# Gated linear attention: next block's q/k product and feature chain moved into the output stage, second layernorm's normalise moved to ScalarE, first x in four loads

### What does this kernel compute?

```python
x = L0_attn_hidden_states                                  # (1, 2048, 512)
x = x + _L0_attn_ref(_layernorm(x), Wq, Wk, Wog, Wig, g_weight)
x = x + _L0_ffn_ref(_layernorm(x), ...)                    # 16 experts, 2 of them for each token
x = x + _L1_attn_ref(_layernorm(x), ...)                   # linear attention
x = x + _L1_ffn_ref(_layernorm(x), ...)                    # selected tokens

def _L0_attn_ref(hidden_states, Wq, Wk, Wog, Wig, g_weight):   # key width K = 32
    q = silu(x @ Wq.T) * K ** -0.5
    k_sig = sigmoid(x @ Wk.T)
    gf = log_sigmoid(-k_sig)
    # S = exp(g_t)[:, None] * S + k_t[:, None] * v_t[None, :];  o_t = q_t @ S
    o = _gla(q, k_sig, x, gf)
    go = o @ Wog.T + x @ Wig.T
    rms = o * rsqrt(mean(o * o) + EPS) * g_weight
    return rms * go * sigmoid(go)
```

### What was edited?

The q/k product of block n+1 is issued on TensorE behind the first output projection of block n, its sigmoids on ScalarE behind the first gate's sigmoid, and its feature chain on VectorE between `post(n, 0)` and `post(n, 1)`; the normalise of block n+2 then stands at the end of block n. The normalise of the second layernorm becomes four ScalarE activations with scale and shift, the shift made on GpSimd in two small operations; for block n it is issued in block n+1, for the last block ahead of the copies of the turned rows. The first 512 rows of x come in four loads of 128 rows, with the constants split in two, and TensorE turns each of those tiles as it is normalised, where it waited for all four.

```diff
@@
 
 _AT = {}
 _n = 0
-for _name, _w in (("ident", P), ("causal", P), ("before", P), ("ones", P), ("own", 16), ("cq", 16), ("ck", 16), ("pre", 16),
+for _name, _w in (("ident", P), ("neghalf", NT), ("causal", P), ("before", P), ("ones", P), ("own", 16), ("cq", 16), ("ck", 16), ("pre", 16),
                   ("expert", NE), ("rank", NE), ("restart", NT * NE), ("decay", NT),
-                  ("neghalf", NT), ("addmask", 3 * P), ("earlier", P), ("slot", SEL),
+                  ("addmask", 3 * P), ("earlier", P), ("slot", SEL),
                   ("number", 2 * NT)):
     _AT[_name] = (_n, _n + _w)
     _n += _w
 NCONST = _n
+EARLY = P + NT
 SMALL = 256
 
 
@@
     tiny = Place(k.small, 0, SMALL)
-    stats2, mv2, rstd2, ve2 = tiny(BT, 6), tiny(BT, 2), tiny(BT), tiny(BT)
+    stats2, mv2, rstd2, ve2, shift2 = tiny(BT, 6), tiny(BT, 2), tiny(BT), tiny(BT), tiny(BT)
     assert put.at <= k.arena_size - KT * NE
     cq, ck, own, pre = c(k, "cq"), c(k, "ck"), c(k, "own"), c(k, "pre")
     q_rows, k_rows = slice(0, 2 * DK), slice(2 * DK, 4 * DK)
 
-    tasks = [("xT", 0, j) for j in range(KT)]
+    tasks = [("xT", 0, j) for j in range(KT)] + [("qk", 0)]
     for n in range(NB):
-        tasks += [("qk", n), ("AT", n), ("KST", n)]
+        tasks += [("AT", n), ("KST", n)]
         if n + 1 < NB:
             tasks += [("xT", n + 1, j) for j in range(KT)]
-        tasks += [("U", n)] + [("o", n, i) for i in range(BT)] + [("oT", n, i) for i in range(BT)]
+        tasks += [("U", n)] + [("o", n, i) for i in range(BT)] + [("oT", n, 0), ("oT", n, 1)]
+        if n + 1 < NB:
+            tasks.append(("qk", n + 1))
+        tasks += [("oT", n, 2), ("oT", n, 3)]
 
     tasks += [("x2T", n, j) for n in range(NB - 1) for j in range(KT)]
     ring = Ring(k.sem, "gla", [4, 5, 6, 7], tasks)
     x_in = [k.sem(f"x_in{n}") for n in range(NB)]
+    first_in = [k.sem(f"first_in{i}") for i in range(BT)]
     s = sems(k, "gla", """w_qk_in w_og_in w_ig_in gw_in ln_stats ln_rstd ln_out xnt_out decay_out qsig_out
              products prefixes k_scaled kd_out features qst_out att_out kst_out state_out o_out square_out rr_out ot_out go_full go_empty sg_out sg_used
-             og_out ln2_stats ln2_rstd ln2_out zero_out zeros_in""")
+             og_out ln2_stats ln2_rstd ln2_shift ln2_out first_out rest_in zero_out zeros_in""")
     dve_done, act_done, pool_done = k.chain["dve"], k.chain["act"], k.chain["pool"]
 
     def bank(task):
@@
 
         @block.sync
         def _(sp):
+            for i in range(BT):
+                sp.dma_start(rows[:, i, 0:D], io["x"][i * P:(i + 1) * P, :]).then_inc(first_in[i], 16)
+            sp.dma_start(k.con[:, EARLY:], io["consts"][:, EARLY:]).then_inc(s["rest_in"], 16)
             for n in range(NB):
-                x = io["x"].rearrange("(t p) d -> p t d", p=P)[:, n * BT:(n + 1) * BT, :]
-                sp.dma_start(rows[:, n * BT:(n + 1) * BT, 0:D], x).then_inc(x_in[n], 16)
-                if n == 0:
+                if n:
+                    x = io["x"].rearrange("(t p) d -> p t d", p=P)[:, n * BT:(n + 1) * BT, :]
+                    sp.dma_start(rows[:, n * BT:(n + 1) * BT, 0:D], x).then_inc(x_in[n], 16)
+                else:
                     sp.dma_start(w_qk, io["w_qk"]).then_inc(s["w_qk_in"], 16)
                     sp.dma_start(w_ig, io["w_ig"]).then_inc(s["w_ig_in"], 16)
                     sp.dma_start(w_og, io["w_og"]).then_inc(s["w_og_in"], 16)
@@
             def prefixes(n):
 
                 pool.wait_ge(s["products"], n + 1)
+                if n == 0:
+                    pool.wait_ge(s["rest_in"], 16)
                 if n:
                     pool.wait_ge(s["qst_out"], n)
                     pool.wait_ge(s["state_out"], n * BT + 1)
@@
 
                     pool.wait_ge(s["ln_out"], n)
                 rsqrt(rstd, ve, mv[:, :, 1], 1.0, s["ln_rstd"])
+            prefixes(0)
             for n in range(NB):
-                prefixes(n)
                 if n + 2 < NB:
                     pool.wait_ge(s["ln_stats"], n + 3)
                     rsqrt(rstd, ve, mv[:, :, 1], 1.0, s["ln_rstd"])
                 for i in range(BT):
                     pool.wait_ge(s["square_out"], n * BT + i + 1)
                     rsqrt(rr[:, i:i + 1], ms[:, i:i + 1], ss[:, i:i + 1], 1.0 / D, s["rr_out"])
+                if n + 1 < NB:
+                    prefixes(n + 1)
                 pool.wait_ge(s["ln2_stats"], n + 1)
+                if n:
+                    pool.wait_ge(s["ln2_out"], n)
                 rsqrt(rstd2, ve2, mv2[:, :, 1], 1.0, s["ln2_rstd"])
+                pool.wait_ge(s["ln2_rstd"], n + 1)
+                pool_done(pool, pool.tensor_tensor(shift2, mv2[:, :, 0], rstd2, ALU.mult))
+                pool.tensor_scalar(shift2, shift2, -1.0, None, ALU.mult).then_inc(s["ln2_shift"], 1)
 
         @block.scalar
         def _(act):
@@
                     act.activation(xnt[n % 2][:, j, :], bank(("xT", n, j)),
                                    ACT.Copy).then_inc(ring.empty(("xT", n, j)), 1)
 
-            act.dma_start(k.con[:, :], io["consts"]).then_inc(k.s_con, 16)
-            xt_out(0)
-            for n in range(NB):
+            act.dma_start(k.con[:, 0:EARLY], io["consts"][:, 0:EARLY]).then_inc(k.s_con, 16)
+            def sigmoids(n):
                 ring.full(act, ("qk", n))
                 if n:
                     act.wait_ge(s["features"], n)
@@
                 act_done(act, act.activation(ksig[q_rows, :], b[k_rows, :], ACT.Sigmoid))
                 act.activation(decay, ksig, ACT.Sigmoid, scale=-1.0).then_inc(s["decay_out"], 1)
                 act.activation(qsig[q_rows, :], b[q_rows, :], ACT.Sigmoid).then_inc(s["qsig_out"], 1)
+
+            def ln2(n):
+                act.wait_ge(s["ln2_shift"], n + 1)
+                for i in range(BT):
+                    t = n * BT + i
+                    ins = act.activation(rows[:, t, D:2 * D], rows[:, t, 0:D], ACT.Identity, bias=shift2[:, i:i + 1],
+                                         scale=rstd2[:, i:i + 1])
+                ins.then_inc(s["ln2_out"], 1)
+
+            xt_out(0)
+            sigmoids(0)
+            for n in range(NB):
                 if n + 1 < NB:
                     xt_out(n + 1)
+                if n:
+                    ln2(n - 1)
                 o_out(n, 0)
                 o_out(n, 1)
                 o_out(n, 2)
@@
                 o_out(n, 3)
                 ot_out(n, 1)
                 sg_out(n, 0)
+                if n + 1 < NB:
+                    sigmoids(n + 1)
                 ot_out(n, 2)
                 sg_out(n, 1)
                 ot_out(n, 3)
                 sg_out(n, 2)
                 sg_out(n, 3)
+            ln2(NB - 1)
             for n in range(NB - 1):
                 for j in range(KT):
                     keep_turned(k, act, ring, n, j)
@@
                                           xn[n % 2][:, i, j * P:(j + 1) * P], ident)
                     mm.then_inc(ring.filled, 1)
 
-            turn_x(0)
-            for n in range(NB):
+            def features(n):
                 if n == 0:
                     pe.wait_ge(s["w_qk_in"], 16)
                 ring.free(pe, ("qk", n))
@@
                     mm = pe.matmul(bank(("qk", n)), w_qk[:, j, :], xnt[n % 2][:, j, :],
                                    start=(j == 0), stop=(j == KT - 1))
                 mm.then_inc(ring.filled, 1)
+
+            for i in range(BT):
+                pe.wait_ge(s["first_out"], i + 1)
+                for j in range(KT):
+                    mm = pe.transpose(bank(("xT", 0, j))[:, i * P:(i + 1) * P], xn[0][:, i, j * P:(j + 1) * P], ident)
+                    if i == BT - 1:
+                        mm.then_inc(ring.filled, 1)
+            features(0)
+            for n in range(NB):
                 if n == 0:
                     pe.wait_ge(s["w_ig_in"], 16)
                 for i in range(BT - 1):
@@
                 turn(n, 0)
                 turn(n, 1)
                 project_out(n, 0)
+                if n + 1 < NB:
+                    features(n + 1)
                 turn(n, 2)
                 project_out(n, 1)
                 turn(n, 3)
@@
 
             def row_stats(n):
 
-                dve.wait_ge(x_in[n], 16)
                 if n:
-
+                    dve.wait_ge(x_in[n], 16)
                     dve.wait_ge(s["ln_out"], n)
                 for i in range(BT):
+                    if n == 0:
+                        dve.wait_ge(first_in[i], 16)
                     done(dve.bn_stats(stats[:, i, :], rows[:, n * BT + i, 0:D]))
                 for i in range(BT):
                     ins = dve.bn_aggr(mv[:, i, :], stats[:, i, :])
@@
                 for i in range(BT):
                     ins = dve.tensor_scalar(xn[n % 2][:, i, :], rows[:, n * BT + i, 0:D], mv[:, i, 0:1],
                                             rstd[:, i:i + 1], ALU.subtract, ALU.mult)
+                    if n == 0 and i < BT - 1:
```

(29 more changed lines are left out.)

### What did one profiled run look like?

How to read it: one execution, slowest core, us unless ns; L and a number is a source line. 1 busy time by engine, 2 the same in 40 slices (tenths; PEclk the granted TensorE clock), 3 DMA queues, 4 the chain that set the end, 5 groups by cost and what they waited for, 6 DMA issues and landing times. The chain is left out here.

```text
span 1209.1 us, 10964 instructions
## 1 busy us (share of the span) xinstructions
PE 1091.7 (90%) x3860; PEld 644.4 (53%) x3860; DVE 488.3 (40%) x954; ACT 294.4 (24%) x585; POOL 229.3 (19%) x254
## 2 busy tenths in 40 slices
PE   4889898999989999999999999998987439898998
PEld 2435443444457777777744545544333228674775
DVE  4596754545110000000026475401778726664000
ACT  2313131340011222221211112113663512343000
POOL 1111111000710000000026356331464310000000
PEclk9899997999989999999999999999898659899999
DMA  9600000030555555566343012000033354232340
GB/s 362 245 0 1 1 1 0 5 145 9 203 214 209 191 184 184 208 217 217 109 148 105 20 50 70 0 1 9 1 124 155 140 201 147 80 105 87 122 156 18
DMA packets 37291, 134.27 MB, mean 111 GB/s; under 512 B 4304, under 2 KB 4304, under 8 KB 34432
## 3 DMA queue, kind: packets, MB, share of 16 engines
q1 hardware_dynamic: 27088, 106.11, 24.4%
q0 software_dynamic: 5664, 18.35, 4.4%
q10 hardware_dynamic: 4496, 9.26, 2.0%
HBM read 95.69 MB, written 38.28 MB: 111 GB/s over the span
## 5 line engine op out<-in xcount | busy, mean ns | idle before, releaser
L1028 PE MATMUL ps<-arena 128*128 128x256 f32 (+1 forms) x768 | 170.4, 382 | 0.7 <-ACT arena L1064 0.7
L1028 PEld LDWEIGHTS ps<-arena 128*128 128x128 f32 (+1 forms) x768 | 140.3, 183 | 34.3 <-issue 7.2
L1098 DVE TENSOR_TENSOR arena<-ps,arena 128x256 f32<-128x256 f32 (+1 forms) x48 | 20.3, 423 | 245.9 <-ACT arena L1072 245.9
L1294 PE MATMUL ps<-xnt,arena 128*128 128x512 f32 x256 | 111.8, 592 | 0.0
L1989 PE MATMUL ps<-arena,xnt 128*128 128x256 f32 x448 | 106.0, 396 | 4.4 <-DVE arena L2146 2.8
L1989 PEld LDWEIGHTS ps<-arena,xnt 128*128 128x128 f32 x448 | 88.8, 200 | 21.4 <-issue 5.8
L1135 POOL DMA_INDIRECT arena<-expert_out,small x32 | 34.6, 1081 | 284.9 <-DMA expert_out<-arena 275.9
L1041 PE MATMUL ps<-arena 128*128 128x512 f32 (+1 forms) x192 | 85.1, 592 | 0.0
L702 PE MATMUL ps<-xnt,arena 128*128 128x512 f32 (+1 forms) x192 | 83.3, 593 | 0.0
L1294 PEld LDWEIGHTS ps<-xnt,arena 128*128 128x128 f32 x256 | 48.1, 190 | 57.4 <-issue 57.4
L1587 PE MATMUL ps<-arena 128*128 128x512 f32 x128 | 65.4, 655 | 13.2 <-DVE rows L1631 9.8
(11 more groups left out here) (300 smaller groups left out, 1448.6 us busy)
## 6 DMA issues: line engine op xcount, KB each, us to landing
arena<-in_w_expert_dram SPq DMA_DIRECT2D x16, 2176.0 KB, 9.0
xnt<-in_chunks_dram SPq DMA_DIRECT2D x48, 512.0 KB, 3.5
rows_kept<-rows SPq DMA_DIRECT2D x4, 2050.0 KB, 7.0
expert_in<-arena SPq DMA_DIRECT2D x1, 8192.0 KB, 33.5
arena<-expert_in SPq DMA_DIRECT2D x16, 512.0 KB, 10.4
expert_out<-arena ACTq DMA_DIRECT2D x16, 512.0 KB, 10.2
rows<-in_x_dram SPq DMA_DIRECT2D x4, 1024.0 KB, 15.8
out_dram<-arena SPq DMA_DIRECT2D x16, 256.0 KB, 2.0
```

Source lines behind the costliest of these rows:

```text
L1028: mm = pe.matmul(ps[0:FROWS[m], up_bank[m], h * CAP:(h + 1) * CAP], up[:, j, lo:lo + FROWS[m]], k.xet[:, j, :], start=(j == 0), stop=(j == ...
L1294: mm = pe.matmul(bank((what, n, i)), xnt[n % 2][:, j, i * P:(i + 1) * P], w[:, j, :], start=(j == 0), stop=(j == KT - 1))
```

### How long did it take before?

| what | value |
|---|---|
| time, median of 3 (lowest to highest) | 1207.91 us (1205.86 to 1209.76) |
| profiled execution, its own time | 1211.29 us |
| its span | 1209.1 us |
| mean granted TensorE clock of the span | 0.952 |
| TensorE busy, 0 to 175 us | 144.01 us |
| VectorE busy, 0 to 175 us | 113.12 us |
| ScalarE busy, 0 to 175 us | 46.12 us |
| granted clock, 20 to 48 us / 48 to 80 us | 0.88 / 1.00 |
| granted clock, 140 to 155 us / 155 to 175 us | 0.89 / 1.00 |

### Faster or slower?

Run time stayed within half a per cent, down by 0.34%.

| what | before | changed kernel |
|---|---|---|
| median of 19 executions each (lowest to highest) | 1207.08 us (1202.46 to 1213.17) | 1202.94 us (1199.2 to 1207.2) |
| span of the profiled execution | 1209.1 us | 1201.0 us |
| first product of the stage behind (the shared expert) starts at | 246.54 us | 239.31 us |

The ratio is 0.9966 with a 95% interval of 0.9949 to 0.9982: about 4.1 us faster (2.2 to 6.2). In the two traces the stage ends 7.2 us earlier (246.54 - 239.31); all behind it is the same code, and took 962.6 and 961.7 us of the two spans. The trace of before comes from one of its longer executions (1211.29 us, where its median is 1207.08), so the traces serve to divide the gain, and the medians to size it.

The account below looks back on a forecast made before the run. TensorE was taken to set the pace in this stage. Gains of 3.0 + 3.0 + 7 + 2.6 less 9.6 lost made 6 us, less about 1.5 for the clock: 1203.4 us, range 1196 to 1210.

Parts of the forecast that it names:

- The waits between the blocks: Between blocks, TensorE's 5.06 us wait for the masked product goes; 3.0 us gained in each of two boundaries.
- short waits: Behind output turns 1 to 3, for banks and the normalise: about 3 us in two boundaries, 2 in the last.
- about 7 us for the last with its outputs: At the last block's boundary: about 7 us gained, its return from half to full clock included.
- How far the chain moved: On VectorE, the next block's feature chain starts some 8 us earlier, between output turn 0 and turn 1.
- The start: In the first block, four loads bring the sigmoids forward until the second block of x binds: 2.6 us gained.
- The end: Before the logits, ScalarE normalises ahead of its copies and TensorE stands: 5.43 us becomes about 15, 9.6 us lost.
- The clock: Between blocks, TensorE's clock may still fall in a boundary: about 1.5 us taken off the gain.
- The case that was named for a time not faster: Half clock at both middle boundaries (2.6 us each) and after the end's stand (2): about 1209.5; same 0.33, slower 0.14.

### Why was the prediction right?

The change made the kernel 4.1 us faster (1202.94 us against a median of 1207.08; ratio 0.9966, 0.9949 to 0.9982), because it gains some 18 us in four blocks and gives 10.6 us of them back at the end: the early feature chain together with VectorE freed of the second layernorm's normalise gains 13.1 us, the four loads 4.7, and the last block's normalise, ahead of ScalarE's copies, costs the 10.6. In the traces the first update of the state starts 4.7 us earlier, the blocks behind it take 13.1 us less, the turns of the second layernorm up to the logits 10.6 us more: 7.2 us net in that pair of executions. The forecast was 1203.4 us, 4.5 below the 1207.91 us then known, faster with a chance of 0.53. That it lies within 0.5 us of the median is in part luck: the gains came 2.2 us larger than forecast (17.8 where 3.0 + 3.0 + 7 + 2.6 = 15.6 were), the loss 1.0 larger, and executions of one kernel differ by 8 to 11 us. What is open is the difference between 7.2 and 4.1 us: of the kernel before the stage was seen in one execution only, a long one (1211.29 us), and the unchanged rest of the program took from 958.5 to 962.6 us in six profiles.

- *The waits between the blocks.* The forecast took 5.06 us of wait for the masked product away, gave back about 3 us of short waits in two boundaries and 2 in the last, and added 1.5 us for the masked product at full clock; for the first two these terms make 3.6, where it wrote 3.0. Measured: 0.51 + 2.24 = 2.75 us, and 0.51 + 1.43 = 1.94 us. Gains of 3.0 and 3.0 us were forecast for the two boundaries and 2.4 and 3.1 came; about 7 us for the last with its outputs, and 7.6 came (49.95 - 44.58 and 28.18 - 25.99), the latter part because TensorE kept full clock: the granted clock from the last update to the turns was 0.89 before and 1.00 after. Part of that was luck: in two other executions of the same code there, behind the same wait of 1.4 us, the update took 1.70 us and not 1.06, and the stretch 26.9 us and not 26.0.
- *How far the chain moved.* About 8 us earlier were forecast; counted from the start of the second block's update of the state, the next chain began after 20.6 us, where that was 33.6 us, so 13 us earlier. No term of the sum hung on that number, since what ended last was counted from the output turns behind the chain.
- *What makes that gain.* Here the reading fell short, though the number held: the forecast put it down to the earlier feature chain. Take the stretch from the first block's update of the state to the turns of the second layernorm. With that layernorm's normalise put back on VectorE and the chain left early, it took 180.89 us against 180.25 before: no gain at all. TensorE's wait was then 5.58 us, one step later, for rows that VectorE normalises behind the layernorm. With the chain put back and the normalise left on ScalarE it took 174.38 us, 5.9 less than before. Both together give 167.18 us. The chain moves the wait; the 3.3 us taken from VectorE (1.41 of wait for the root, 1.92 of work) shorten what stands behind it. Each is worth its full price only with the other. The medians point the same way, in an estimate that takes the shares as additive, with 4.9 us gained by the four loads and 12.0 lost in the stand at the end, each as its own run gave it: the early chain alone comes to -2.1 us (1206.84 - 1204.04 - 4.9), the normalise alone to 6.2 (1206.84 - 1207.78 - 4.9 + 12.0), both together to 11.2 (4.1 - 4.9 + 12.0).
- *The start.* 2.6 us were forecast, 4.7 came. The mechanism held: the sigmoids come earlier until VectorE waits for the second block of x (7.60 us, at 18.51 us), and the chain begins 3.75 us earlier (25.47 to 21.72). The rest is the clock: behind it the turns of the second block of x took 1.97 us here, at full clock, and 3.67 us before, at half. With nothing changed but the place of the last block's normalise, far behind, they took 3.62 us in another execution, and the first update came at 40.58 us, 3.1 us earlier than before. With one load put back it came at 43.57 us and the kernel took 1207.83 us, 4.9 us longer than the changed one.
- *The end.* 9.6 us were forecast as lost, 10.6 were. ScalarE works in order and its next instruction was the last block's normalise, which waits for the last output turn, the root and the shift until 212.47 us; TensorE had filled four banks by then and stood 8.01 us. With the normalise moved behind the twelve copies, one line, the stretch went from 15.93 back to 5.36 us and the kernel took 1190.93 us (0.9866, 0.9818 to 0.9913). That the term was only 1 us small is chance, since two errors in it stood against each other. Its parts were nearly right: from the last projection to the first free bank it took 9.9 us (216.02 - 206.10), where 9.6 were forecast (the parts that it named make 8.9), with 2.9 us for the four normalises and not 2.4. But TensorE fills the four banks in the first 1.9 us of that, so only 8.0 us are lost; and behind the stand it worked at half clock for most of the time (granted 0.59 from 216.00 to 222.03 us), so that the 48 turns took 1.91 + 6.08 us and not 5.43, 2.6 us more, for which the sum had no term.
- *The clock.* 1.5 us were set aside for a clock that falls in a boundary. It fell in one of the two: the turns behind the same wait of 2.24 us took 3.62 us in the first and 1.97 us in the second, at half and at full clock. The case that was named for a time not faster was half clock at both middle boundaries (2.6 us each) and after the stand at the end (2 us), with 1209.5 us; from its own terms it is 1207.91 - 6 + 7.2 = 1209.1. It came true in one boundary, where the turns were 1.65 us longer, and at the end.

The windows that the clock is read from, of the kernel before (first fence) and of the changed one; columns are stretch, length, busy time (instructions) of TensorE, its weight loads, VectorE, ScalarE, GpSimd, then granted clock, DMA share and GB/s:

```profile
195.70:223.90 28.20, 27.92 (x80) 12.04 (x81) 13.32 (x21) 8.55 (x19) 3.03 (x8) 0.89 0.00 1
223.90:229.30 5.40, 5.40 (x50) 5.18 (x49) 4.09 (x8) 5.19 (x11) 0.85 (x2) 1.00 0.00 0
```

```profile
180.00:206.10 26.10, 25.25 (x80) 11.12 (x81) 13.39 (x22) 11.48 (x23) 3.97 (x11) 1.00 0.00 1
206.10:222.00 15.90, 7.89 (x49) 7.54 (x47) 4.08 (x8) 9.07 (x16) 1.64 (x4) 0.68 0.00 1
```

In the last of them TensorE is busy for 7.89 of 15.90 us, and has 0.68 of its clock, where it had all of it before.

### What carries over to other kernels?

Work that moves to an engine with time to spare still takes a place in that engine's order: ask for each instance, the last one above all, what it waits for and what stands behind it there. Here four instructions of 2.9 us cost 10.6 us, and one line gave them back. Where a wait is taken away in front of one consumer, look for the next consumer of the same engine in the same block: an earlier chain gained nothing until the work behind it became shorter too, so two parts of a change can be worth 13.1 us together and -0.6 and 5.9 us alone, as single executions showed here.

### What did the runs show of the hardware?

- The same code behind the same wait ran at either clock. In the changed kernel 16 turns behind 2.24 us of wait took 3.62 us (half clock, 1.2 GHz; granted 0.52 from 84.40 to 87.95 us); in the kernel with only the last block's normalise moved, the same up to there, they took 1.97 us behind 2.23 us (full clock, 2.4 GHz; granted 1.00 from 82.1 to 88.0 us). Ahead of the last block's update it was the other way round: behind 1.43 us it ran at full clock in the first, and behind 1.44 us at half clock for a part in the second (granted 0.76 from 180 to 187 us). So waits of this size cost up to 1.7 us more in some executions. The Trainium skill says in "TensorE: Matmul & The Clock Gate", Part 1, that the monitor behind the clock works in a window that runs free and is not set to the kernel's start, so that the place where the clock changes differs from run to run; these two executions are in keeping with that, and do not prove it.
- Four ScalarE activations with scale and shift from memory took 2.93 us, four copies of the same shape 2.06 us; the copies read PSUM and the activations SBUF, and no run separates that from the two operands. The Trainium skill states in "ScalarE: Activation LUTs", section "What ACT_TABLE_LOAD costs", about 93 ns for each such operand; eight of them are an estimate of 0.74 us, and the trace shows 0.87, the change of source included.
